# Group-norm sums as column tiles on TensorE, and layer norm of later tiles in pieces of four during the steps

**Profiler page.** The page is one execution under the profiler, slowest core; times in us unless marked ns, Lnnn a source line. Parts: engine busy times, 40 slices in busy tenths (PEclk is TensorE's granted clock), DMA queues, the critical chain, the costliest instruction groups (busy, mean ns, idle before and its releaser), DMA issues.

```text
span 306.5 us, 13114 instructions
## 1 busy us (share of the span) xinstructions
PE 249.8 (81%) x5498; PEld 207.9 (68%) x5498; DVE 204.1 (67%) x662; ACT 163.1 (53%) x381; POOL 75.4 (25%) x178
## 2 busy tenths in 40 slices
PE   0075655998889988898889869529999999999994
PEld 0074544877767767677767655329999999999993
DVE  1778975477878777777887660997556556557430
ACT  3312332366666666666666451315676666766661
POOL 1069961122222223222222340491000000000000
PEclk9995555799999999999999977967999999999999
DMA  8330000000020001000100012201222222222261
GB/s 138 49 69 0 3 0 2 2 5 2 4 38 2 4 2 35 10 2 2 24 19 4 2 32 63 87 25 53 77 95 81 94 88 90 94 80 96 82 150 37
DMA packets 23908, 13.38 MB, mean 44 GB/s; under 512 B 19562, under 2 KB 19818, under 8 KB 23850
## 3 DMA queue, kind: packets, MB, share of 16 engines
q1 hardware_dynamic: 21770, 12.02, 15.0%
q10 hardware_dynamic: 2080, 0.52, 1.0%
HBM read 10.19 MB, written 2.34 MB: 41 GB/s over the span
## 4 chain that ended last, share of the span: by engine, by line
PE 66%; DVE 15%; ACT 10%; issue 4%; DMA 2%; POOL 0%; SPq 0%; ACTq 0%; DVEq 0%; POOLq 0%
PE psum L1139 14%; PE psum L1129 12%; PE psum L1056 9%; PE psum L1020 7%; ACT pT L533 6%; PE psum L1150 6%; PE psum L995 4%; ACT vv L540 3%; PE psum L1030 3%; PE psum L984 3%; PE psum L1112 3%; DVE xh L697 2%; DMA X<-in_x 2%; PE psum L989 2%; DVE bst L662 1%
## 5 line engine op out<-in xcount | busy, mean ns | idle before, releaser
L583 ACT ACTIVATE wsT<-psum 128x384 f32<-128x384 f32 x96 | 40.6, 491 | 18.6 <-PE psum L1129 18.1
L1129 PE MATMUL psum<-ident,ws 128*128 128x128 f32 x288 | 40.4, 288 | 8.1 <-DVE ws L837 8.1
L1139 PE MATMUL psum<-wsT,win 128*64 128x80 f32 x1024 | 43.6, 239 | 0.4 <-ACT smp L589 0.4
L834 DVE TENSOR_TENSOR ws<-tg 128x144 f32<-128x144 f32 (+2 forms) x192 | 42.7, 292 | 0.0
L1139 PEld LDWEIGHTS psum<-wsT,win 128*64 128x64 f32 x1024 | 38.3, 140 | 5.9 <-ACT wsT L583 5.2
L1129 PEld LDWEIGHTS psum<-ident,ws 128*128 128x128 f32 x288 | 32.5, 146 | 10.6 <-DVE ws L837 8.5
L1056 PE MATMUL psum<-xT,wqkg 64*128 64x128 f32 x384 | 33.4, 310 | 7.0 <-ACT vv L540 4.8
L589 ACT ACTIVATE smp<-psum 128x320 f32<-128x320 f32 x64 | 24.5, 435 | 21.7 <-PE psum L1139 21.7
L851 DVE TENSOR_TENSOR SQ<-psum,Y 128x64 f32<-128x64 f32 x32 | 7.2, 224 | 42.4 <-PE psum L1150 42.4
L526 ACT ACTIVATE qk<-psum 128x512 f32<-128x512 f32 x32 | 19.1, 597 | 30.3 <-PE psum L1056 30.3
L1056 PEld LDWEIGHTS psum<-xT,wqkg 64*128 64x128 f32 x384 | 27.7, 208 | 10.9 <-issue 8.0
(11 more groups left out here) (151 smaller groups left out, 408.9 us busy)
## 6 DMA issues: line engine op xcount, KB each, us to landing
win<-padded SPq DMA_DIRECT2D x32, 128.0 KB
win<-padded SPq DMA_DIRECT2D x32, 124.0 KB
out<-SQ SPq DMA_DIRECT2D x6, 128.0 KB, 3.5
padded<-X SPq DMA_DIRECT2D x42, 16.0 KB
X<-in_x SPq DMA_DIRECT2D x2, 256.0 KB, 6.0
X<-in_x ACTq DMA_DIRECT2D x2, 256.0 KB, 6.0
padded<-X SPq DMA_DIRECT2D x16, 14.0 KB
out<-SQ SPq DMA_DIRECT2D x2, 96.0 KB, 3.1
```

Source lines behind the costliest of these rows:

```text
L583: nc.scalar.activation(wsT[:, b, 3 * a:3 * a + 3].rearrange("s k t -> s (k t)"), bank[a][:, 0:3 * P], ACT.Copy).then_inc(S["wsT_ok"], 1)
L834: i = nc.vector.tensor_tensor(to, across.unsqueeze(3).to_broadcast([P, 3, TX, n]), down[:, :, y0:y0 + n].unsqueeze(2).to_broadcast([P, 3, ...
L1129: i = nc.tensor.transpose(bank[k // 3][:, k % 3 * P:k % 3 * P + P], ws[:, b, k], ident[:])
L1139: i = nc.tensor.matmul(bank[3 + s_ // 4][C * g:C * g + C, 0:LO * 64].rearrange("c (k r n) -> c k r n", k=LO, r=2)[:, :, :, s_ % 4 * SH:s_ ...
```

**Timings so far.**

| what | value |
|---|---|
| time, median of 3 runs | 307.83 us (306.93 to 308.2) |
| the profiled execution | 308.29 us, its span 306.5 us |
| busy share of the span | TensorE 81%, VectorE 67%, ScalarE 53%, GpSimd 25% |
| x in SBUF, first half and second half | 6.45 and 9.19 us |
| sums ready for the first matmul, then `ab` ready | 14.77 and 18.16 us |
| transpose L984 of steps 0 to 6 starts | 24.75, 27.28, 31.76, 37.43, 49.02, 57.85, 61.90 us |
| transpose L984 of step 31 starts | 163.2 us |

**Reference program.**

```python
g = group_norm(x)                                # mean and variance over all pixels and 2 channels
h = layer_norm(g) * ln_g + ln_b                  # over the 64 channels of a pixel
q, k, v = h @ Wq, h @ Wk, h @ Wv                 # 8 heads of 32
attn = softmax(q k^T / sqrt(32))                 # along the 64 rows n, for each column
x = x + (sigmoid(h @ Wg + bg) * (attn @ v)) @ Wo + bo
x = x + deformable_conv_3x3(group_norm(x), kernel, bias, offset_kernel, offset_bias)
```

**Patch.** In the prelude TensorE sums x and its squares over pixels: each group of four tiles (256 columns) is multiplied by a 32-column constant, four such groups side by side in the columns of the array; VectorE reduces the 128 x 256 results in PSUM, and one more matmul adds over the partitions. The squares of the second half are split between ScalarE and VectorE. Warm-up matmuls stand between these (10, 6, 4, 8). PRE is 2 tiles; tiles 2 to 7 are normalised by VectorE after the `xh` of step 0, the others by GpSimd in pieces of four, each with its statistics on VectorE in steps 3 to 8. GpSimd makes the Newton steps (three instead of four) for tiles 2 to 7, 8 to 15 and 16 to 31, from a seed by VectorE. The bias is added to X in pieces of four. The loads of Wv move to ScalarE's queue, and the iotas of `base` move into the branch that uses them. Declarations and semaphore names are left out of the diff.

```diff
@@ -40,7 +40,7 @@
 assert WH * WX * SH == P and WY <= WH * SH
 LAST = 4
 
-WARM_FIRST, WARM_AT, WARM_UP = 14, 4, 6
+WARM_FIRST, WARM_AT, WARM_UP = (10, 6, 4, 8), 4, 6
 VW = DH + 1
 EPS = 1e-5
 
...
@@ -218,8 +219,10 @@
                 body(t, t)
 
         N_W, N_SMALL, N_PAD = 14, 13, 2 * YB
-        PRE = 4
-        STATS = (PRE, NT // 2), (NT // 2, NT)
+        PRE, PRE2 = 2, 8
+        CHUNK = 4
+        STATS_AT = {3 + i: (j, j + CHUNK) for i, j in enumerate(range(PRE2, NT, CHUNK))}
+        ROOTS = (PRE, PRE2), (PRE2, NT // 2), (NT // 2, NT)
         RESULTS = 0, 8, 16, 24, 30, NT
         TURN_AT, TURNED = NT + 1, (0, 8, 14, 15)
         STORED = 0, 8, 16, 24, NT - 1
@@ -265,12 +268,9 @@
                 half = slice(C * r, C * r + C)
                 weights.append((wqkg[half, 0:2].rearrange("c a f -> c (a f)"), w))
                 weights.append((wqkg[half, 2], Wg[:, r * P:r * P + P]))
-            for r in range(2):
-                for h2 in range(2):
-                    weights.append((wv[C * r:C * r + C, h2].rearrange("c (hp d) -> c hp d", d=DH), Wv.rearrange("c (hp h d) -> c h hp d", h=2, d=DH)[:, h2]))
             weights += [(dst[C * h:C * h + C], src.rearrange("(c o) -> c o", o=1)) for dst, src in ((lng, ln_g), (lnb, ln_b)) for h in range(2)]
             weights += [(bgr[:, a:a + 1], bg.rearrange("(a p o) -> a p o", a=2, o=1)[a]) for a in range(2)]
-            assert len(weights) == N_W
+            assert len(weights) + 4 == N_W
             for dst, src in weights:
                 sp.dma_start(dst, src).then_inc(S["w_in"], 16)
             smalls = [(bob[:], bo.partition_broadcast(P)), (wo[:], Wo.rearrange("(a p) c -> p a c", p=P))]
@@ -375,31 +375,69 @@
             nc.gpsimd.affine_select(out=ident[:], in_=ident[:], compare_op=ALU.not_equal, fill=1.0, base=0,
                                     pattern=[[-1, P]], channel_multiplier=1).then_inc(S["ident_ok"], 1)
             nc.gpsimd.memset(mean_of[:], 1.0 / (N * L * CG)).then_inc(S["ones_ok"], 1)
+            nc.gpsimd.memset(over32[:], 1.0 / 32).then_inc(S["over_ok"], 1)
             nc.gpsimd.memset(eps[:], EPS).then_inc(S["ones_ok"], 1)
             nc.gpsimd.memset(zeros[:], 0.0).then_inc(S["zeros_ok"], 1)
             nc.gpsimd.memset(vv[:, :, :, :, DH:].rearrange("p b l hp v -> p (b l hp v)"), 2.0).then_inc(S["twos_ok"], 1)
 
+            done = [0]
+
+            def roots(n):
+
+                first, last = ROOTS[n]
+                var, r, h = mv[:, first:last, 1], rstd[:, first:last], lroot[:, first:last]
+
+                def chain(ins):
+
+                    done[0] += 1
+                    ins.then_inc(S["newton"], 1)
+                    pool.wait_ge(S["newton"], done[0])
+
+                pool.wait_ge(S["seed_ok"], n + 1)
+                for i in range(3):
+                    chain(nc.gpsimd.tensor_tensor(h, r, r, ALU.mult))
+                    chain(nc.gpsimd.tensor_tensor(h, h, var, ALU.mult))
+                    chain(nc.gpsimd.tensor_scalar(h, h, -0.5, 1.5, ALU.mult, ALU.add))
+                    last_ = nc.gpsimd.tensor_tensor(r, r, h, ALU.mult)
+                    if i < 2:
+                        chain(last_)
+                last_.then_inc(S["std_ok"], 1)
+
+            def ys(first):
+
+                shape = [P, CHUNK, C]
+                at = slice(first, first + CHUNK)
+                nc.gpsimd.tensor_tensor(Y[:, at], tiles(X, first, first + CHUNK), ab[:, 0, 0].unsqueeze(1).to_broadcast(shape), ALU.mult).then_inc(S["ytmp_ok"], 1)
+                pool.wait_ge(S["ytmp_ok"], (first - PRE2) // CHUNK + 1)
+                nc.gpsimd.tensor_tensor(Y[:, at], Y[:, at], ab[:, 1, 0].unsqueeze(1).to_broadcast(shape), ALU.add).then_inc(S["y_ok"], 1)
+
+            def xbias(first):
+
+                at = tiles(X, first, first + CHUNK)
+                nc.gpsimd.tensor_tensor(at, at, bob[:].unsqueeze(1).to_broadcast([P, CHUNK, C]), ALU.add).then_inc(S["xbias"], 1)
+
             pool.wait_ge(S["ab_ok"], 1)
-            for i, (at, upto) in enumerate(STATS):
-                part = slice(at, upto)
-                shape = [P, upto - at, C]
-                nc.gpsimd.tensor_tensor(Y[:, part], tiles(X, at, upto), ab[:, 0, 0].unsqueeze(1).to_broadcast(shape), ALU.mult).then_inc(S["ytmp_ok"], 1)
-                pool.wait_ge(S["ytmp_ok"], i + 1)
-                nc.gpsimd.tensor_tensor(Y[:, part], Y[:, part], ab[:, 1, 0].unsqueeze(1).to_broadcast(shape), ALU.add).then_inc(S["y_ok"], 1)
-
+            roots(0)
             pool.wait_ge(S["small_in"], 16 * N_SMALL)
-            pool.wait_ge(S["y0_ok"], 2)
-            pool.wait_ge(S["y_ok"], 2)
-            nc.gpsimd.tensor_tensor(X[:], X[:], bob[:].unsqueeze(1).to_broadcast([P, NT, C]), ALU.add).then_inc(S["xbias"], 1)
+            pool.wait_ge(S["y0_ok"], 4)
+            xbias(0)
+            ys(8)
+            xbias(4)
+            ys(12)
+            xbias(8)
+            ys(16)
+            xbias(12)
+            ys(20)
+            roots(1)
+            xbias(16)
+            ys(24)
+            xbias(20)
+            ys(28)
+            xbias(24)
+            xbias(28)
+            roots(2)
 
             pool.wait_ge(S["ident_ok"], 1)
-            for h in range(2):
-                b = base[64 * h:64 * h + 64].rearrange("p j (ky kx a) -> p j ky kx a", ky=3, a=2)
-                for a, pattern, first, per_row in ((0, [[0, NT], [1, 3], [0, 3]], 0, 1), (1, [[2, NT], [0, 3], [1, 3]], h, 0)):
-                    nc.gpsimd.iota(b[:, :, :, :, a], pattern, base=first, channel_multiplier=per_row,
-                                   allow_small_or_imprecise_dtypes=True).then_inc(S["base_ok"], 1)
-                    pool.wait_ge(S["base_ok"], 2 * h + a + 1)
-
 
             for h in range(2):
                 rows_ = slice(64 * h, 64 * h + 64)
...
@@ -501,15 +547,19 @@
         @block.scalar
         def _(act):
             load_x(act, 1)
-            for q, ready in ((0, "x_inA"), (1, "x_inB")):
-                act.wait_ge(S[ready], 32)
-                part = slice(q * HALF, q * HALF + HALF)
-                nc.scalar.activation(SQ[:, part], X[:, q::2], ACT.Square).then_inc(S["sq"], 1)
+            for r in range(2):
+                for h2 in range(2):
+                    act.dma_start(wv[C * r:C * r + C, h2].rearrange("c (hp d) -> c hp d", d=DH),
+                                  Wv.rearrange("c (hp h d) -> c h hp d", h=2, d=DH)[:, h2]).then_inc(S["w_in"], 16)
+            act.wait_ge(S["x_inA"], 32)
+            nc.scalar.activation(SQ[:, 0:HALF], tiles(X, 0, HALF), ACT.Square).then_inc(S["sq"], 1)
+            act.wait_ge(S["x_inB"], 32)
+            nc.scalar.activation(SQ[:, HALF:HALF + HALF // 2], tiles(X, HALF, HALF + HALF // 2), ACT.Square).then_inc(S["sq"], 1)
 
             act.wait_ge(S["var"], 1)
             nc.scalar.activation(broot[:], gvar[:], ACT.Sqrt).then_inc(S["root"], 1)
             act.wait_ge(S["ones_ok"], 2)
-            act.wait_ge(S["bn_ok"], 2)
+            act.wait_ge(S["bn_ok"], 1)
             nc.scalar.activation(lroot[:, 0:PRE], mv[:, 0:PRE, 1], ACT.Sqrt, bias=eps[:, 0:1]).then_inc(S["lroot_ok"], 1)
 
             nc.scalar.activation(warm[:], eps[:], ACT.Tanh)
@@ -623,84 +673,71 @@
 
         @block.vector
         def _(dve):
-            def coefficients(n):
-
-                sums = bank[7][:, 0:2 * C].rearrange("p (s g c) -> p s g c", s=2, c=CG)
-                dve.wait_ge(S["tot"], n)
-                nc.vector.tensor_reduce(gst[:], sums, AX.X, ALU.add).then_inc(S["mean"], 1)
-                dve.wait_ge(S["mean"], 3 * n - 2)
-                nc.vector.tensor_tensor(gsq[:], gst[:, 0], gst[:, 0], ALU.mult).then_inc(S["mean"], 1)
-                dve.wait_ge(S["mean"], 3 * n - 1)
-                nc.vector.scalar_tensor_tensor(gvar[:], gst[:, 1], EPS, gsq[:], ALU.add, ALU.subtract).then_inc(S["var"], 1)
-                a, b = (ab[:, i].rearrange("p t (g c) -> p t g c", c=CG) for i in range(2))
-                dve.wait_ge(S["root"], n)
-                nc.vector.reciprocal(gvar[:], broot[:]).then_inc(S["mean"], 1)
-                dve.wait_ge(S["mean"], 3 * n)
-                nc.vector.scalar_tensor_tensor(gsq[:], gst[:, 0], -1.0, gvar[:], ALU.mult, ALU.mult).then_inc(S["bsq"], 1)
-                dve.wait_ge(S["bsq"], n)
-                for t in range(2):
-                    nc.vector.tensor_copy(a[:, t], gvar[:].unsqueeze(2).to_broadcast([P, GROUPS, CG]))
-                    i = nc.vector.tensor_copy(b[:, t], gsq[:].unsqueeze(2).to_broadcast([P, GROUPS, CG]))
-                i.then_inc(S["ab_ok"], 1)
-                dve.wait_ge(S["ab_ok"], n)
-
-            for q, ready in ((0, "x_inA"), (1, "x_inB")):
-                dve.wait_ge(S[ready], 32)
-                nc.vector.tensor_reduce(stat[:, q, 0], X[:, q::2].rearrange("p j c -> p c j"), AX.X, ALU.add)
-            for q in range(2):
-                dve.wait_ge(S["sq"], q + 1)
```

(144 more changed lines are left out.)

**After the run.** New time over old: 0.9629, so faster.

The changed kernel takes 296.07 us (median of 4 runs, 294.46 to 298.89) against 307.38 us before (median of 4 runs): the ratio is 0.9629, with a 95% interval of 0.9537 to 0.9721; the slowest of the four runs, 298.89 us, was in a slower state of the chip and is left out of the ratio. The profiled execution took 295.06 us, its span is 293.3 us, 13.2 us shorter than the span before.

A forecast was written before the change was run, and what follows sets the result against it. VectorE's statistics were taken to bound the pipeline up to step 4, the round through TensorE, VectorE and ScalarE from step 6. 307.83 - 12 (gained by step 5) + 2 (given back) = 297.8 us, between 293.5 and 302.

The forecast's parts named there:

- The new sums bring `ab` to 13.6 instead of 18.16 us: Prelude: x complete at 9.19, half-length squares end near 10, column tiles overlap, so `ab` at 13.6 instead of 18.16 us.
- Step 0's transpose at about 16 us, since two tiles are normalised while GpSimd is idle: Prelude's end: avoiding the 1.92 us operation beside GpSimd, transpose at about 16 instead of 24.75, 8.8 us gained.
- 3.7 us given back in and behind step 0: Tiles 2 to 7 normalised between step 0's `xh` and `xT`, 2.7 us; GpSimd's first Newton chain about 1 us late.
- Long `xh`, statistics and Newton chain leave steps 1 to 3: Steps 1 to 4: the 3.58 us `xh`, 16 tiles' statistics (2.11 us and aggregation) and 3.3 us Newton chain leave.
- TensorE stays at the lower clock through step 4, which takes 9 us: Steps 1 to 4 at the lower clock: 4.5, 5.5, 6 and 9 us, warm-up included.
- Step 5 starts near 46 us, 12 us gained: Everything before step 5 together: it starts near 46 instead of 57.85 us, 12 us gained in all.
- Statistics of four tiles a step cost 0.3 us each, 2 us in all: Steps 3 to 8: about 1 us of statistics each against 0.8 us idle VectorE; 0.3 us a step given back, 2 us.
- The way to a slower kernel that was named: First ten steps: GpSimd's short operations delay VectorE, starved TensorE stays at lower clock, over 12 us lost, 311 us; slower 0.03.

The follow-up runs named there:

- the new steps alone: The changed kernel with the prelude sums of the kernel before put back, all else as changed; 298.44 us, ratio 0.9755.

**Why the prediction was right in sign and size, and which terms it missed.**

The measured 296.07 us lies 1.7 us under the forecast of 297.8, inside its range. **The cause of the gain is that VectorE no longer holds TensorE up in the prelude and in the first four steps (13.29 us by the start of step 4), and that TensorE's clock is therefore up again before step 4 (3.06 us more); 3.13 us are given back in steps 6 to 9, where the statistics now stand.** That makes 13.22 us, and the spans of the profiled executions differ by 13.2; the medians lie 11.3 us apart.

- *The new sums bring `ab` to 13.6 instead of 18.16 us.* It was ready at 14.23. The last squares were ready at 9.77 us, but TensorE first worked off four warm-up matmuls (9.67 to 10.83 us), so the last reduction started only at 11.46. The row by which the column tiles were priced, eight records in 0.45 us, is four fp32 matmuls, each recorded twice; four column tiles of 256 columns took 0.64 us. With the new sums alone in the kernel before, step 0's transpose came 3.79 us earlier and step 31's 3.49, the wait of 3.56 us ahead of step 4 stayed, and the kernel took 303.93 us instead of 307.15.
- *Step 0's transpose at about 16 us, since two tiles are normalised while GpSimd is idle.* It started at 16.69. The operation that took 1.92 us for four tiles beside GpSimd took 0.29 for two. The gain up to there is 8.06 us (8.8 forecast): 3.93 from `ab`, 4.13 from what follows it.
- *3.7 us given back in and behind step 0.* Step 0 took 4.92 us instead of 2.53, so 2.39. The Newton chain on GpSimd, put at about 4 us, took 3.3 and held VectorE's third `xh` up for 0.62 us, against an estimate of 1 us, and that idle time did not lengthen step 1 (4.24 us, 4.48 before).
- *Long `xh`, statistics and Newton chain leave steps 1 to 3.* The mechanism held. With the rest of the change and the sums of before the kernel took 298.44 us, and step 31's transpose came 9.21 us earlier. Steps 1 to 3 went from 21.74 to 14.12 us while TensorE's busy time stayed at 12 us. With GpSimd's operations cut into pieces in the kernel before and nothing else changed, the `xh` of 3.58 us took 0.45, step 3 began 6.05 us earlier (in part because the clock fell later, at about 27 us) and the kernel took 303.90 us instead of 307.36. With nine operations taken out of the Newton chain, step 4 began 2.00 us earlier relative to step 0. In step 3 alone 5.87 us went (11.59 to 5.72): before, TensorE sat idle there for 2.90 us behind the statistics of 16 tiles and for 3.56 us behind the chain. The share of the statistics is read from that wait; they were not moved alone.
- *TensorE stays at the lower clock through step 4, which takes 9 us.* This is the step that failed. The clock rose at about 35.3 us, before step 4's transpose, and step 4 took 5.77 us; the forecast for steps 1 to 4 was 25 us (4.5, 5.5, 6, 9) and they took 19.89 (4.24, 4.16, 5.72, 5.77). So step 4 makes 3.23 us of the miss, and step 2 1.34. Step 5 began at 41.50 and not at 46 us, and the gain up to there was 16.35 and not 12 us. That the clock is worth this much by itself was shown by filling TensorE's idle time ahead of step 4 in the kernel before: the clock rose at 47 to 48 us and step 4 took 5.50 us instead of 8.83, with the same VectorE work. That it comes back early because the waits of steps 1 to 3 are gone fits the two halves of the change: with the new steps alone it rose between 34 and 35 us, with the new sums alone only between 54 and 55.
- *Step 5 starts near 46 us, 12 us gained.* The forecast's own terms give less: 8.8 gained, 3.7 given back, and steps 1 to 4 in 25 instead of 30.57 us make 10.7 us and a start at 47.2 us. The two figures meet only if the 1 us of waiting for the Newton chain is counted within step 1's 4.5 us. Held against these 10.7, the measured gain of 16.35 us is 5.7 us larger, and 5.1 of these lie in steps 1 to 4.
- *Statistics of four tiles a step cost 0.3 us each, 2 us in all.* They cost 3.13 us: 4.72 or 4.73 us instead of 4.05 in each of steps 6 to 8, and 5.25 in step 9 with the seed of the Newton steps. The 0.8 us a step of idle VectorE in the profile lies in waits for TensorE inside the step, while the statistics come in one piece ahead of the `og` that TensorE waits for. The statistics of step 4, by contrast, were hidden beside its warm-ups: with the warm-ups left out step 4 fell to 4.72 us and step 5 rose from 4.05 to 5.21.

Of the steps before, these rows show GpSimd's bias addition, beside which the `xh` that started at 28.12 us lasted 3.58 us, to 31.70, and TensorE's wait behind the statistics of 16 tiles:

```profile
27.12 4.50 POOL L393 TENSOR_TENSOR X<-X,bob 128x2048 f32<-128x2048 f32 x1 [0.17 <-POOL Y L388]
...
41.66 1.08 PE L1020 MATMUL psum<-vv,pT 64*64 64x33 f32 x32 [2.90 <-DVE xT L716]
```

These rows of the changed kernel show the give-back in step 8. VectorE's operations run back to back, and TensorE waits 0.95 us for `og` at the end of them; GpSimd is idle here, so it is no part of it:

```profile
55.40 0.60 DVE L709 BATCH_NORM_STATS2 bst<-Y 128x6 f32<-128x64 f32 x4
...
56.04 0.38 DVE L713 BATCH_NORM_AGGREGATE mv<-bst 128x2 f32<-128x6 f32 x4
...
56.45 0.42 DVE L748 SCALAR_TENSOR_TENSOR og<-tg,psum 128x256 f32<-128x256 f32 x1
...
56.93 0.45 PE L1058 MATMUL psum<-wo,og 128*64 128x64 f32 x8 [0.95 <-DVE og L748]
```

The errors had opposite signs: 4.35 us too little gained by step 5, 1.13 us too little given back after it. That the median of 296.07 us came within 1.7 us of the forecast is in part luck: the sum for step 5 was 1.3 us better than its terms, and the executions that were traced gained 13.2 us where 10 were forecast. The way to a slower kernel that was named, a TensorE starved by GpSimd's short operations until step 10, did not come: between 36 and 66 us the granted clock was 1.00.

VectorE's operation beside GpSimd's is told by the Trainium skill, page "SBUF — State Buffer", section "SBUF: two separate sides": the shared port pair is an exclusive lock, held for the whole instruction by whichever starts first, and a VectorE operation needs it in a two-port mode, or with two inputs in SBUF beside a GpSimd operation that reads SBUF. The traces agree in the length: an `xh` of 0.34 us lasted 3.58 us beside GpSimd's bias addition of 4.50 us and 2.25 us beside a memset of 2.02 us, and in the changed kernel never longer than 0.85 us beside pieces of 0.73 us. In the order they agree only roughly, as the `xh` of 2.25 us has its start recorded 0.15 us ahead of the memset's. On the clock, the Trainium skill, page "TensorE: Matmul & The Clock Gate", Part 1 ("The HAM clock gate"), says that the throttled state is the default and that activity releases it. The kernel before agrees where TensorE's idle time ahead of step 4 was filled with matmuls: the rise moved from between 57 and 58 to between 47 and 48 us.

**What to carry to other kernels.**

Where a helper engine prepares data for later, cut its long operations to the length that a waiting VectorE operation can bear, and look at what the helper does next: with the pieces alone its iotas, come early, took back 2.58 of 6.05 us. When a stall is taken out of a stretch at the lower clock, price the steps behind it at both levels: the clock's return was worth 3 us in one step here. Work spread over steps was free here only where its engine or its reader waited anyway (beside the warm-ups of step 4), so compare its place with the wait and not only its length with the idle share.

**What the runs showed of the hardware.**

- A GpSimd operation that only writes, a memset or an iota, holds up a VectorE tensor_scalar like one that reads: 2.25 us beside the memset, 0.93 and 1.84 us beside the iotas, instead of 0.34 and 0.17 to 0.18. With the sums of before put back into the changed kernel, `xh` met the memset too (2.10 us beside 2.02). Whether they meet hangs on hundredths of a microsecond: with its start recorded 0.15 us ahead of the memset's, `xh` was held up; 0.17 us ahead, in the changed kernel, it took 0.34 us.
- Not every VectorE operation is held up so. With GpSimd's operations in pieces in the kernel before, six operations of the Newton chain (scalar_tensor_tensor and tensor_tensor, 128x28) ran from 43.43 to 44.73 us beside the same memset (43.40, 2.02 us) and took 0.19 us each, as they do alone; the `xh` behind them, at 44.77, took 0.73 us.
- The time of the clock's rise is not fixed by the program. The changed kernel and the one without step 4's warm-ups have the same instructions on TensorE up to step 4, but it rose at about 35.3 us in the first and between 31 and 32 us in the second, whose step 3 took 4.33 us instead of 5.72. Nor is the clock equal in all executions of one kernel: in 14 of the kernel before, the six with a mean granted clock of 0.916 took 307.18 to 308.03 us, the five with 0.927 or more 304.93 to 306.44. The profiled execution had 0.916, so part of the 3.06 us that step 4 gained may be missing in others; no trace of those is kept.
